# Mixed inputs of the projections formed on VectorE from the fourth chunk on, with later waits and new orders

## The edit

For chunks 3 to 7 VectorE forms the difference d = now - before once, and from it the three mixed inputs d * mix + before. A projection is then one product of the plain weights with the mixed input. Chunks 0 to 2 stay as they were. Where VectorE waited right after an instruction for its end, it now waits ahead of the instruction that reads the result (`done` and `after`); `scores` is split into `peak` (the maxima) and `scores` (the subtraction), which can have other work between them. The orders of all five engines are drawn up anew; of those, only the start of VectorE's is shown.

```diff
+BLENDED = 3
+MIXING_PARTS = {"blend": 4, "exponent": 4, "exp": 4, "numerator": 2, "inverse": 4}
...
     "vector": {
...
+        "blend": (None, None, None, None, None, None, None, None, None, None, None, None, 46, 47, 48, 51, 95, 96,
+            106, 110, 219, 225, 260, 261, 290, 292, 295, 296, 331, 335, 336, 337),
+        "query": (52, 104, 173, 214, 255, 333, 382, 418),
+        "peak": (72, 75, 77, 79, 81, 83, 89, 90, 126, 128, 135, 137, 138, 142, 144, 148, 185, 186, 190, 191, 194,
...
+        "scores": (74, 76, 78, 80, 82, 84, 91, 92, 127, 129, 136, 139, 141, 143, 147, 149, 187, 188, 192, 193, 195,
...
+        xd = sb("xd", [P, NC])
+        xm = sb("xm", [P, 3, NC])
...
+            def done(st, ins):
+
+                chain[0] += 1
+                ins.then_inc(dve_step, 1)
+                made[st] = chain[0]
+
+            def after(st):
+
+                dve.wait_ge(dve_step, made[st])
...
+                elif k == 1:
+                    wait_moved(dve, ("mixed", g))
+                else:
+                    wait_moved(dve, ("attended", g, b))
...
+            def blend(st):
+                _, g, i = st
+                if g < BLENDED:
+                    return
+                n = npad(g)
+                x, d = xT1_2[:, g % 2, 0:n], by_batch(xd[:, 0:ctok(g)])
+                if i == 0:
+                    wait_moved(dve, ("turn", 0, g, None))
+                    done(st, v.tensor_tensor(d, now(x), before(x), ALU.subtract))
+                else:
+                    after(("blend", g, 0))
+                    if g > BLENDED:
+                        wait_full(dve, (("key", "value", "receptance")[i - 1], g - 1))
+                    v.scalar_tensor_tensor(by_batch(xm[:, i - 1, 0:ctok(g)]), d, cols[:, 1 + i:2 + i], before(x),
+                                           ALU.mult, ALU.add).then_inc(blended, 1)
...
                 v.tensor_tensor_scan(mx[:, 0:n], decay_row[:, 0:n], k_sb[:, 0:n], NEG, ALU.add, ALU.max)\
                     .then_inc(maximum_ready, 1)
-                dve.wait_ge(maximum_ready, g + 1)
...
-                link(v.tensor_tensor(now(ev[:, 0:n]), now(ex[:, 1, 0:n]), now(v_sb[:, 0:n]), ALU.mult))
+                done(st, v.tensor_tensor(now(ev[:, 0:n]), now(ex[:, 1, 0:n]), now(v_sb[:, 0:n]), ALU.mult))
...
-            def scores(st):
+            def peak(st):
                 u = NQ * START[st[1]] + st[2]
                 dve.wait_ge(scores_full, u + 1)
                 s = bank_s[u % 2][:, 0:SQ].rearrange("p (h m) -> p h m", m=M)
-                link(v.tensor_reduce(smax[:, u % 2, :], s, AX_X, ALU.max))
+                done(st, v.tensor_reduce(smax[:, u % 2, :], s, AX_X, ALU.max))
+
+            def scores(st):
+                u = NQ * START[st[1]] + st[2]
+                s = bank_s[u % 2][:, 0:SQ].rearrange("p (h m) -> p h m", m=M)
+                after(("peak", st[1], st[2]))
...
             def project(st, i):
 
                 g = st[1]
+                if g >= BLENDED:
+                    pe.wait_ge(blended, 3 * (g - BLENDED) + i + 1)
+                    wait_bank(pe, st)
+                    fill_done(mm(shared_bank(st)[:, 0:ctok(g)], part(("wkT", "wvT", "wrT")[i]), xm[:, i, 0:ctok(g)],
+                                 start=True, stop=True), st)
+                    return
```

More of the change, by code:

```diff
@@ L70 @@
           "rwkv", "mixed", "query", "ask")
-MIXING_PARTS = {"exponent": 4, "exp": 4, "numerator": 2, "inverse": 4}
+BLENDED = 3
+MIXING_PARTS = {"blend": 4, "exponent": 4, "exp": 4, "numerator": 2, "inverse": 4}
 ATTENTION = ("replicate", "context", "keys", "stack", "weigh", "turn_heads", "attended")
-ATTENTION_PARTS = ("scores", "turn_probs", "probs_v")
+ATTENTION_PARTS = ("scores", "peak", "turn_probs", "probs_v")
 WARM = 65
@@ L120 @@
     "sync": {
[L121 to L127, removed]
+        "load": (0, 1, 6, 9, 11, 15, 16, 17, 19, 22, 23, 27, 31, 34, 37, 39),
@@ L128 @@
+        "replicate": (2, 3, 4, 18, 20, 24, 30, 35, 44, 45, 51, 58, 59, 66, 67, 69),
+        "keys": (5, 7, 10, 28, 32, 36, 38, 48, 52, 56, 60, 64, 68, 74, 76, 81),
+        "stack": (8, 12, 21, 29, 33, 42, 43, 50, 53, 57, 61, 65, 71, 75, 79, 82),
+        "query": (13, 25, 40, 46, 54, 62, 72, 77),
+        "ask": (14, 26, 41, 47, 55, 63, 73, 80),
+        "store": (49, 70, 78, 83, 84),
     },
     "gpsimd": {
-        "stats0": (0, 1, 2, 3, 6, 7, 16, 28),
-        "exponent": (None, 4, None, None, None, 9, None, None, None, 14, None, None, None, 21, None, None, None, 30,
-            None, None, None, 97, None, None, None, 119, None, None, None, 136, None, None),
@@ L133 @@
[L133 to L137, removed]
[6 rows of a table removed]
+        "stats0": (0, 1, 2, 4, 6, 7, 17, 18),
+        "exponent": (None, 3, None, None, None, 10, None, None, None, 14, None, None, None, 19, None, None, None, 33,
+            None, None, None, 97, None, None, None, 121, None, None, None, 136, None, None),
@@ L144 @@
+        "denominator": (5, 13, 23, 29, 73, 108, 130, 148),
+        "split": (8, 9, 11, 15, 16, 21, 22, 24, 25, 26, 32, 42, 43, 50, 61, 68),
+        "stats1": (12, 20, 45, 71, 93, 126, 143, 157),
+        "stats2": (27, 28, 55, 57, 79, 89, 104, 105, 123, 137, 150, 154, 179, 187, 191, 195),
+        "hidden": (30, 31, 34, 35, 36, 37, 38, 39, 40, 41, 46, 47, 48, 49, 51, 52, 53, 54, 56, 58, 59, 60, 62, 63,
[6 rows of a table added]
             224, 225, 226, 227, 228),
-        "support": (44, 71, 115, 165, 207),
+        "support": (44, 76, 116, 164, 209),
@@ L156 @@
[L156 to L164, removed]
@@ L165 @@
-        "turn_heads": (64, 67, 122, 125, 188, 209, 261, 268, 311, 345, 395, 409, 468, 496, 509, 522),
-        "turn2": (71, 72, 149, 150, 200, 220, 272, 280, 326, 373, 407, 418, 484, 508, 521, 523),
-        "hidden": (76, 77, 79, 80, 85, 86, 87, 90, 97, 99, 102, 110, 118, 119, 126, 131, 132, 133, 135, 141, 142,
[7 rows of a table removed]
-        "down": (91, 92, 93, 94, 104, 105, 106, 107, 127, 128, 129, 130, 136, 137, 138, 139, 145, 146, 147, 148, 157,
[5 rows of a table removed]
+        "turn0": (0, 8, 14, 22, 31, 40, 78, 331),
+        "key": (1, 13, 23, 34, 70, 235, 300, 350),
@@ new lines @@
+        "value": (2, 15, 16, 36, 82, 265, 311, 362),
+        "exp": (3, 4, 6, 7, 19, 21, 24, 26, 32, 33, 38, 41, 63, 64, 69, 71, 80, 84, 121, 122, 254, 264, 268, 269,
+            326, 327, 338, 339, 353, 358, 381, 393),
+        "receptance": (5, 20, 28, 35, 72, 270, 308, 356),
+        "keys": (9, 10, 17, 56, 75, 113, 124, 209, 228, 277, 281, 333, 357, 403, 414, 454),
+        "split": (11, 12, 18, 29, 30, 37, 39, 52, 54, 65, 67, 83, 102, 125, 145, 154),
+        "turn1": (25, 61, 135, 187, 236, 340, 387, 422),
@@ new lines @@
+        "query": (27, 66, 141, 198, 249, 342, 390, 432),
+        "scores": (42, 43, 44, 48, 49, 50, 57, 58, 85, 86, 98, 99, 105, 106, 114, 115, 165, 166, 174, 175, 179, 180,
+            185, 186, 227, 229, 233, 234, 243, 244, 250, 251, 282, 287, 294, 295, 305, 309, 315, 328, 360, 361, 372,
+            373, 382, 384, 391, 394, 415, 416, 431, 434, 441, 444, 449, 455, 471, 478, 479, 481, 484, 485, 497, 500),
+        "turn_probs": (45, 46, 47, 51, 53, 55, 59, 60, 90, 95, 101, 104, 111, 116, 118, 119, 172, 173, 177, 178, 182,
+            183, 195, 196, 231, 232, 238, 245, 247, 252, 255, 256, 285, 293, 297, 298, 314, 320, 324, 330, 367, 368,
+            376, 383, 386, 389, 399, 402, 419, 428, 435, 442, 447, 448, 459, 468, 480, 486, 493, 495, 498, 506, 509,
+            514),
@@ L181 @@
+        "turn_heads": (62, 68, 123, 132, 188, 210, 261, 266, 313, 343, 392, 407, 461, 499, 511, 522),
+        "turn2": (73, 74, 147, 148, 206, 226, 271, 279, 323, 371, 406, 417, 487, 510, 521, 523),
+        "hidden": (76, 77, 79, 81, 87, 88, 89, 96, 97, 100, 103, 112, 117, 120, 126, 131, 133, 134, 136, 142, 143,
[7 rows of a table added]
+        "down": (91, 92, 93, 94, 107, 108, 109, 110, 127, 128, 129, 130, 137, 138, 139, 140, 149, 150, 151, 152, 157,
[5 rows of a table added]
             526, 527, 535, 536, 537, 538, 543, 544, 545, 546, 551, 552, 553, 554, 558, 559, 560, 561, 567, 568, 569,
@@ L184 @@
     "tensor": {
-        "warm": (0, 4, 5, 8, 11, 12, 13, 14, 15, 19, 20, 21, 22, 23, 28, 29, 30, 33, 34, 36, 37, 39, 40, 42, 43, 44,
[3 rows of a table removed]
[L189 to L194, removed]
@@ L210 @@
-        "turn2": (114, 116, 208, 210, 272, 300, 357, 367, 423, 472, 517, 532, 615, 643, 658, 665),
-        "router": (121, 213, 374, 540, 671),
-        "hidden": (122, 123, 127, 130, 134, 137, 142, 146, 147, 148, 157, 164, 169, 170, 182, 185, 189, 193, 196,
[7 rows of a table removed]
-        "down": (136, 138, 141, 145, 150, 151, 154, 156, 165, 174, 181, 186, 190, 191, 194, 199, 202, 203, 206, 207,
[7 rows of a table removed]
-        "gated": (187, 192, 197, 212, 219, 253, 274, 279, 292, 319, 337, 360, 379, 392, 402, 416, 425, 438, 450, 475,
-            487, 509, 534, 548, 570, 572, 588, 613, 625, 662, 667, 669, 690, 697, 711, 716, 725, 733, 739, 741),
```

(115 more changed lines are left out.)

40 lines of the change are left out of this document (removed), and 71 rows, old and new, of the table PLACES.

## The computation

```python
prev_x = jnp.pad(x, ((0, 0), (1, 0), (0, 0)))[:, :-1, :]
k_in = x * mix_k + prev_x * (1.0 - mix_k)
v_in = x * mix_v + prev_x * (1.0 - mix_v)
r_in = x * mix_r + prev_x * (1.0 - mix_r)
key = jnp.einsum('btc,dc->btd', k_in, wk)
value = jnp.einsum('btc,dc->btd', v_in, wv)
receptance = jax.nn.sigmoid(jnp.einsum('btc,dc->btd', r_in, wr))
wkv = _wkv_scan(key, value, time_decay, time_first)
rwkv = receptance * wkv
return jnp.einsum('btc,dc->btd', rwkv, wo)
```

## Baseline

| what | value |
|---|---|
| time, median of 3 (lowest to highest) | 368.73 us (367.51 to 368.9) |
| the profiled execution, time and span | 369.25 us, 367.5 us |
| TensorE busy | 347.8 us (95% of the span) |
| weight loads busy | 302.9 us (82%) |
| ScalarE busy | 284.0 us (77%) |
| VectorE busy | 270.5 us (74%) |
| GpSimd busy | 250.6 us (68%) |
| TensorE in the chain that ended last | 78% |
| VectorE in that chain | 10% |

### Its profile

How to read it: one execution, slowest core, us unless ns; L and a number is a source line. 1 busy time by engine, 2 the same in 40 slices (tenths; PEclk the granted TensorE clock), 3 DMA queues, 4 the chain that set the end, 5 groups by cost and what they waited for, 6 DMA issues and landing times.

```text
span 367.5 us, 7321 instructions
## 1 busy us (share of the span) xinstructions
PE 347.8 (95%) x2130; PEld 302.9 (82%) x2130; DVE 270.5 (74%) x766; ACT 284.0 (77%) x650; POOL 250.6 (68%) x296
## 2 busy tenths in 40 slices
PE   2999999979989989999999999999999999999994
PEld 1788898979889989998788888888888877778873
DVE  7999998998898787699978777887637335937222
ACT  2444465787999889898889996888788984899992
POOL 3667735975887664485877676667576674798882
PEclk9999999999999999999999999999999998999999
DMA  6547463401824232232005222340230000000000
GB/s 203 158 111 189 142 126 107 128 21 56 183 66 73 87 73 52 88 71 62 1 3 121 50 57 69 64 129 0 88 90 0 2 0 2 29 0 2 2 0 30
DMA packets 32938, 25.12 MB, mean 68 GB/s; under 512 B 23073, under 2 KB 27649, under 8 KB 32898
## 3 DMA queue, kind: packets, MB, share of 16 engines
q1 hardware_dynamic: 32898, 24.64, 26.5%
HBM read 18.22 MB, written 6.41 MB: 67 GB/s over the span
## 4 chain that ended last, share of the span: by engine, by line
PE 78%; DVE 10%; DMA 3%; issue 2%; ACT 2%; POOL 2%; SPq 1%; DVEq 0%; ACTq 0%; POOLq 0%
PE bank_z L1296 8%; PE bank_y L1311 7%; PE bank_z L1298 7%; PE bank_z L1297 7%; PE bank_y L1313 7%; PE bank_y L1312 7%; PE bank_y L1258 6%; PE bank_o L1248 6%; PE bank_m L1231 4%; PE bank_m L1324 4%; PE bank_s L1222 3%; PE bank_o L1252 2%; PE bank_m L1175 2%; PE bank_m L1176 2%; DMA k_stack<-k_spill 2%
## 5 line engine op out<-in xcount | busy, mean ns | idle before, releaser
L618 POOL TENSOR_TENSOR hid_lo<-hid,hid_hi 128x512 fp32r<-128x512 f32 (+1 forms) x160 | 170.3, 1075 | 68.4 <-ACT hid L815 66.4
L811 ACT ACTIVATE hid_hi<-bank_z,pk 128x512 fp32r<-128x512 f32 (+1 forms) x160 | 96.9, 605 | 13.7 <-PE bank_z L1298 8.8
L815 ACT ACTIVATE hid<-bank_z,pk 128x512 f32<-128x512 f32 (+1 forms) x160 | 96.7, 604 | 1.3 <-POOL hid_lo L618 1.3
L1296 PE MATMUL bank_z<-x_hi,w_lo 128*128 128x512 f32 (+1 forms) x160 | 62.4, 390 | 1.2 <-ACT hid L815 1.1
L1311 PE MATMUL bank_y<-hid_hi,w_lo 128*128 128x512 f32 (+1 forms) x160 | 62.2, 389 | 0.7 <-POOL hid_lo L618 0.6
L1139 DVE SCALAR_TENSOR_TENSOR resid<-bank_m,gates,resid 128x128 f32<-128x128 f32 x128 | 36.5, 342 | 27.5 <-PE bank_m L1324 26.9
L1313 PE MATMUL bank_y<-hid_lo,w_hi 128*128 128x512 f32 (+1 forms) x160 | 56.1, 351 | 0.0
L1312 PE MATMUL bank_y<-hid_hi,w_hi 128*128 128x512 f32 (+1 forms) x160 | 56.1, 350 | 0.0
L1298 PE MATMUL bank_z<-x_hi,w_hi 128*128 128x512 f32 (+1 forms) x160 | 55.8, 349 | 0.0
L1297 PE MATMUL bank_z<-x_lo,w_hi 128*128 128x512 f32 (+1 forms) x160 | 55.7, 348 | 0.0
L1258 PE MATMUL bank_y<-pk 128*128 128x256 f32 x130 | 33.7, 384 | 6.7 <-DVE w_before L859 6.7
(11 more groups left out here) (125 smaller groups left out, 691.8 us busy)
## 6 DMA issues: line engine op xcount, KB each, us to landing
k_stack<-k_spill SPq DMA_DIRECT2D x16, 308.0 KB, 3.8
w_raw<-w SPq DMA_DIRECT2D x16, 256.0 KB, 3.0
q_stack<-q_spill SPq DMA_DIRECT2D x8, 384.0 KB, 3.4
k_stack<-k_spill SPq DMA_DIRECT2D x16, 154.0 KB, 4.0
q_spill<-q_parts SPq DMA_DIRECT2D x8, 256.0 KB, 2.1
k_spill<-k_parts SPq DMA_DIRECT2D x64, 19.2 KB, 1.9
resid<-x SPq DMA_DIRECT2D x8, 128.0 KB, 4.4
q_spill<-q_parts SPq DMA_DIRECT2D x8, 128.0 KB, 2.0
```

Source lines behind the costliest of these rows:

```text
L618: nc.gpsimd.tensor_tensor(hid_lo[:, i % HIDS, 0:n], hid[:, i % HS, 0:n], hid_hi[:, i % HIDS, 0:n].bitcast(F32), ALU.subtract).then_inc(hid ...
L811: nc.scalar.activation(hid_hi[:, i % HIDS, 0:n], z, ACT.Relu, bias=bias)
L815: nc.scalar.activation(hid[:, i % HS, 0:n], z, ACT.Relu, bias=bias).then_inc(hid_ready, 1)
L1296: mm(z, w1_lo[:, at], hi, start=True, stop=False)
```

## Expected

TensorE was taken to bound most of the span, with VectorE the full one before 100 us. From 368.7 us, minus 5.3 for products, plus 2.0 for blends, minus about 0.6 for waits: 364.8 us, range 359.5 to 370.0 us.

## On the chip

Faster: a run takes 0.62% less time than it did.

The changed kernel takes 366.32 us, the median of 20 executions (364.31 to 368.86). The kernel before takes 368.81 us beside it, also the median of 20 (367.31 to 371.64). The ratio is 0.9938, with a 95% interval of 0.9912 to 0.9963: faster by 2.5 us.

What follows compares the result with a forecast made beforehand.

Steps and rivals of the forecast that it cites:

- new orders: Redrawn instruction orders of the engines: taken as neutral, with a wide error.
- TensorE's products saved: Projections of chunks 3 to 7: 15 products dropped, 6.6 us, of which about 12, 5.3 us, count.
- VectorE's blends given back: Added VectorE work, 11.5 us: chunks 5 to 7 mostly fit; about 2 of 4.6 us early comes through.
- waits at the readers: VectorE's waits moved to the reading instructions: under 0.2 us at a place, about 0.6 us saved in all.
- the discount for chunk 3: Chunk 3's products lie among warm-ups, where TensorE has slack, so about 12 of 15 products count.
- The prediction's route to a slower kernel: Blends delay first expert group 4.6 us, later score and gate work 3 us; 4.0 us saved; about 372 us; slower: 0.20.

## Review

### Why the prediction was right in its direction, and which of its terms were not

The main cause of the outcome: TensorE bounds the kernel, and the fifteen second products that it no longer makes were on its path. With the new orders, the later waits and the blends in place but TensorE still making two products, the kernel was 3.55 us slower than the one before; with TensorE using the blends, one product in place of two, it was 2.5 us faster. That step is worth 6.0 us, and what the orders cost takes about half of it back. The prediction had 364.8 us, the measurement 366.32 us, within the range of 359.5 to 370.0 us.

| step | predicted | measured, by kernels with that part changed |
|---|---|---|
| TensorE's products saved | -5.3 us | -6.0 us (blends made, second products dropped: from +3.55 to -2.5 us against the kernel before), an earlier release of a buffer included; -5.7 to -5.9 us without blends and without that release, at equal mean clock |
| VectorE's blends given back | +2.0 us | +0.4 us (no blends 372.31 us, blends formed and unused 372.75 us; not told from nothing) |
| waits at the readers | -0.6 us | -0.7 us (old orders with these waits alone 368.82 us beside 369.5 us, ratio 0.9947 to 1.0018, not told from nothing) |
| new orders | 0 | +3.1 us with the waits (no blends and two products, 372.31 us beside 369.2 us), +3.8 us if the 0.7 us is taken off |

The table takes the steps in one order: first the new orders, then the blends, then the products. In the other order it reads differently: blends and dropped products in the old orders cost 12.2 us, and the new orders then gain 14.7 us.

TensorE's saving: right in mechanism, a little too small. The price of a product, 0.44 us by the chain of waits, holds: nine products of chunks 5 to 7 gave 3.7 us. What failed is the discount for chunk 3. It was taken to lie among warm-up products and to be free already. But with its three second products dropped, the stretch from its first product to chunk 4's first fell from 23.38 to 22.67 us with the blends formed, and from 23.25 to 22.08 us without them: 0.7 and 1.2 us of their 1.3 us came through. A stretch that holds filler work is not a stretch without a path.

A step that the prediction doesn't have: the blends also free a buffer. ScalarE may overwrite half of the transposed input as soon as the blends have read it, and no longer waits for the projections. Wherever it still waited for them in the new orders, with the blends formed and unused or with no blends at all, it was idle for 1.8 to 2.3 us before writing chunk 6's input, and TensorE then for 1.07 us at about 75 us (73 us where the second products were dropped); in the changed kernel neither wait is there. This part was not run by itself.

VectorE's cost: the prediction expected about 2 of the 4.6 us of early blends to come through. With two products they did not: with the blends added, VectorE was busy 2.6 us more in the first 66.6 us and this stretch grew by 0.1 us. With one product they delayed TensorE by 0.6 us between chunk 3 and chunk 4, and the earlier release made up for it. One product and no blends took 367.78 us, not faster than the whole change.

The new orders: the step that failed most. "The new orders I take as neutral" was worth 3.1 to 3.8 us, more than the whole net gain. Without blends, in the new orders, TensorE's idle time is 370.3 - 347.1 = 23.2 us against 19.7 us before, and the two stretches from the first product of the first expert group to that of the third take 51.25 + 50.62 = 101.9 us against 45.26 + 52.85 = 98.1 us. In them lies a hole of 2.3 us, ahead of a score product that waits for VectorE and its chain of twelve small gate instructions, and behind it about 1.5 us is lost at a lower clock; the kernel before has no such hole there, but a stretch at a lower clock further on (0.98 over 71 us). At a mean clock of 0.994 to 0.995 both kernels keep their distance, 372.3 us against 369.2 us.

Yet the orders are not a mistake to be dropped. With the blends put into the old orders, at the places tried, the kernel took 381.39 us beside 369.2 us. There the added VectorE work came through: TensorE waited 4.5 us ahead of the products of mixed inputs (0.1 us in the changed kernel), the first expert product ended 4.8 us later, and the stretch from the third expert group's first product to the fourth's grew by 8.9 us, up to about 5 us of it with the lower clock behind such holes. So the orders buy a place for the blends, and their price is over half of what TensorE saves. The prediction's route to a slower kernel, VectorE's work delaying the expert groups, was real; it is what happened without the new orders.

Two of the errors, the orders (3.8 us) against VectorE's cost and TensorE's saving (1.6 + 0.7 us), offset each other in part. That the sum missed by only 1.5 us is luck to that extent. What stays open is whether orders exist that hold the blends and cost nothing: moving the twelve gate instructions of the second expert group behind seven of the score steps gave 367.8 us, no gain, and no other order was tried.

### What to carry to other kernels

On an engine that bounds the kernel, price removed work by the start-to-start time in the chain of waits, and count it also where filler surrounds it. Treat a re-drawn order as a term of its own: it can cost more than the change gains, and the blends cost under 1 us in the new orders here, and in the old ones the kernel with them lost 12 us. When a buffer gets a new reader, look at who waits for the old one: its release can be worth as much as the cost of the work added. To split such a change, keep its orders and switch its halves off one by one (work added and unused, work removed and not replaced), and list every wait that goes with each half.

### What the runs showed of the hardware

TensorE's clock fell behind short holes, and not in every trace that has one. The windows of the kernel without blends, around its hole of 2.3 us:

```profile
110.00:112.00 2.00, 0.51 (x5) 0.32 (x3) 1.97 (x4) 0.50 (x2) 2.00 (x3) 1.00 0.00 0
112.00:114.00 2.00, 1.11 (x6) 0.77 (x7) 2.00 (x7) 0.78 (x3) 1.20 (x3) 0.88 0.00 0
114.00:116.00 2.00, 2.00 (x10) 2.00 (x11) 1.24 (x4) 1.48 (x6) 0.80 (x2) 0.50 0.16 35
116.00:118.00 2.00, 2.00 (x15) 2.00 (x15) 0.96 (x2) 1.85 (x5) 1.92 (x4) 0.77 0.93 222
```

A granted clock of 0.50 is 1.2 GHz in place of 2.4 GHz. TensorE had been busy 1.6 of 4 us ahead of it. The changed kernel has the same hole at 108 us (busy 3.79 of 6 us), and in its profiled execution the clock stayed at 1.00. In the trace with the blends in the old orders the clock was 0.79 from 167 to 180 us, around a hole of 2.42 us, and 0.89 from 210 to 225 us, around one of 2.49 us. Over the changed kernel's 20 executions the time goes with the mean clock: 364.3 to 364.7 us at 0.998 to 0.999, 365.3 to 366.7 us at 0.994 to 0.995, 367.7 to 368.9 us at 0.984 to 0.985, and one of 365.1 us at 0.991. The same program thus spreads over 4.5 us, more than the change is worth, and a single profile (364.47 us, clock 0.998) shows it near its best. Where the clock fell in the slower ones isn't shown, as only one was profiled.

Small VectorE instructions with two inputs in SBUF can be stretched many times over beside GpSimd: 1.20 us for two elements a partition behind the start of a GpSimd instruction, 0.16 us in a gap between two.
